# Moving two groups of transposes of an attention kernel in TensorE's order, with ScalarE and VectorE reordered to match

## What was changed

On TensorE, z of unit u + 1 is transposed ahead of the scores of u, and yn of u - 2 behind attention of u - 1. VectorE forms zT's low part first and masks and takes maxima in pairs. ScalarE normalizes y and rounds h one iteration later, at the iteration's start behind zT, and normalizes x ahead of modulating h.

```diff
 # ScalarE, iteration(u, p), behind evacuate_zT(u + 1)
+                if is_unit(u - 2):
+                    norm_y(u - 2)
+                if is_unit(u - 3):
+                    round_h(u - 3)
+                if is_unit(u + 2) and not is_iteration(u, 0):
+                    norm_x(u + 2)
                 if is_iteration(u, 2):
                     act.wait_ge(mod_ready, 1)
                 if is_unit(u - 2):
                     modulate_h(u - 2)
                     tanh_h(u - 2)
-                if is_unit(u + 2) and not is_iteration(u, 0):
-                    norm_x(u + 2)
                 if is_unit(u + 1):
                     evacuate_q(u + 1)
...
-                if is_unit(u - 1):
-                    norm_y(u - 1)
-                if is_unit(u - 2):
-                    round_h(u - 2)
...
 # VectorE, iteration(u, p)
-                if is_unit(u):
+                if is_iteration(u, 0):
+                    mask_scores(0, 0)
+                    silu_cond()
+                    find_max(0, 0)
+                    evacuate_zT(1)
+                    mask_scores(0, 1)
+                    find_max(0, 1)
+                else:
+                    if is_unit(u + 1):
+                        evacuate_zT(u + 1)
                     mask_scores(u, 0)
-                if is_iteration(u, 0):
-                    silu_cond()
-                if is_unit(u):
+                    mask_scores(u, 1)
                     find_max(u, 0)
-                if is_unit(u + 1):
-                    evacuate_zT(u + 1)
-                if is_unit(u):
-                    mask_scores(u, 1)
-                    find_max(u, 1)
-                    mask_scores(u, 2)
-                    mask_scores(u, 3)
-                if is_iteration(u, 0):
-                    place_k(1)
-                if is_unit(u):
-                    find_max(u, 2)
-                if is_unit(u + 1) and not is_iteration(u, 0):
+                    find_max(u, 1)
+                mask_scores(u, 2)
+                mask_scores(u, 3)
+                if is_unit(u + 1):
                     place_k(u + 1)
-                if is_unit(u):
-                    find_max(u, 3)
+                find_max(u, 2)
+                find_max(u, 3)
...
 # TensorE, iteration(u, p)
+                if is_unit(u + 1):
+                    transpose_z(u + 1)
                 if is_unit(u):
                     score(u)
-                if is_unit(u + 1):
-                    transpose_z(u + 1)
                 if is_iteration(u, 0):
                     first_values()
-                if is_unit(u - 2):
-                    transpose_y(u - 2)
                 if is_unit(u - 1):
                     attend(u - 1, 1 - p, 0)
                     attend(u - 1, 1 - p, 1)
+                if is_unit(u - 2):
+                    transpose_y(u - 2)
                 if is_iteration(u, 0):
                     transpose_cond()
```

More of the change, by code:

```diff
@@ L724, in round_last @@
                 nc.scalar.activation(last_hi[:, :, tokens], last_silu[:, :, tokens], ACT.Copy).then_inc(last_hi_ready, 1)
+            norm_y(LAST - 2)
+            round_h(LAST - 3)
             modulate_h(LAST - 2)
@@ L1333, in _ @@
             score(LAST)
-            transpose_y(LAST - 2)
             attend(LAST - 1, 1 - p, 0)
             attend(LAST - 1, 1 - p, 1)
+            transpose_y(LAST - 2)
             pe.wait_ge(v_staged, NU)
```

## What the kernel has to compute

```python
xn = layer_norm(x, norm_w, norm_b)
q, k = xn @ q_w + q_b, xn @ k_w + k_b              # 16 heads of 16
att = einsum('bnhl,bmhl->bnmh', q, k) + (1.0 - mask) * -1000000.0
att = softmax(att, axis=2)
v = (xn @ v_w + v_b) * mask
y = einsum('bnmh,bmhl->bnhl', att, v)
scale, shift = split(silu(emb) @ emb_w + emb_b, 2)
h = layer_norm(y, sb_norm_w, sb_norm_b) * (1.0 + scale) + shift
out = x + silu(h) @ out_w + out_b
```

## The kernel as it stood

| | |
|---|---|
| time, median of 3 runs | 420.83 us (418.53 to 421.05) |
| profiled execution, its own time / span | 421.18 us / 419.4 us |
| TensorE busy | 404.8 us (97%) |
| VectorE busy | 381.8 us (91%) |
| ScalarE busy | 310.3 us (74%) |
| GpSimd busy | 274.1 us (65%) |
| granted TensorE clock, mean | 0.988 |
| the chain that ended last | TensorE 88%, VectorE 6%, issue 3% |

### Profiler output for the unedited kernel

One profiled execution on the slowest core, in us unless ns is written; L12 is line 12 of the kernel. 1 busy time (PEld: TensorE's weight loads), 2 busy tenths in 40 slices (PEclk: granted clock), 3 DMA queues, 4 the chain that ended last, 5 costly groups with the idle time before them and its releaser, 6 DMA issues.

```text
span 419.4 us, 17715 instructions
## 1 busy us (share of the span) xinstructions
PE 404.8 (97%) x6471; PEld 379.3 (90%) x6471; DVE 381.8 (91%) x1054; ACT 310.3 (74%) x707; POOL 274.1 (65%) x335
## 2 busy tenths in 40 slices
PE   8989979999999999999999999999999999999966
PEld 6779969999999999999999999999999999999955
DVE  2697989999999999999999999999999999998895
ACT  3545777787878777888887777878877778786751
POOL 3145656767776767777666767777667676776671
PEclk9999999999999999999999999999999999999986
DMA  7422221232322222332322223232222222111202
GB/s 233 158 54 68 53 58 34 56 90 77 90 77 55 74 67 59 77 89 77 82 69 65 71 51 83 77 89 77 62 79 64 62 65 64 52 52 52 53 27 75
DMA packets 46594, 30.58 MB, mean 73 GB/s; under 512 B 11935, under 2 KB 45934, under 8 KB 46574
## 3 DMA queue, kind: packets, MB, share of 16 engines
q1 hardware_dynamic: 46560, 30.33, 26.9%
q10 hardware_dynamic: 14, 0.01, 0.0%
HBM read 13.02 MB, written 8.39 MB: 51 GB/s over the span
## 4 chain that ended last, share of the span: by engine, by line
PE 88%; DVE 6%; issue 3%; POOL 1%; DMA 1%; ACTq 0%; POOLq 0%; ACT 0%; DVEq 0%
PE proj L1117 22%; PE av_ps L1178 14%; PE s_all L1166 12%; PE proj L1141 10%; PE proj L1206 10%; PE s_all L1157 8%; PE proj L1109 4%; PE proj L1191 3%; DVE scores L874 2%; PE s_all L1233 1%; PE proj L1270 1%; DMA y_yn<-in_L_cond_v_b 1%; DVE score_max L884 1%; DVE k_blocks L863 1%; PE s_all L1206 0%
## 5 line engine op out<-in xcount | busy, mean ns | idle before, releaser
L446 POOL TENSOR_TENSOR scores<-scores,score_max 128x512 f32<-128x512 f32 x128 | 133.6, 1044 | 39.9 <-DVE score_max L884 39.9
L874 DVE TENSOR_TENSOR scores<-s_all,mask_bias 128x512 f32<-128x512 f32 x128 | 84.8, 683 | 14.6 <-PE s_all L1157 13.4
L884 DVE TENSOR_REDUCE score_max<-scores 128x8 f32<-128x512 f32 x128 | 86.9, 680 | 2.2
L617 ACT ACTIVATE h_half<-proj,shift,gain 128x64 f32<-128x64 f32 x240 | 74.0, 413 | 0.5 <-PE proj L1191 0.2
L606 ACT ACTIVATE probs_T<-s_all 128x512 f32<-128x512 f32 x128 | 69.5, 599 | 3.1 <-PE s_all L1166 3.1
L1178 PEld LDWEIGHTS av_ps<-v_blocks,probs_T 128*64 128x64 f32 x2048 | 62.6, 138 | 7.8 <-issue 5.9
L1178 PE MATMUL av_ps<-v_blocks,probs_T 128*64 128x34 f32 x2048 | 66.4, 225 | 2.1 <-DVE y_yn L902 0.7
L1166 PE MATMUL s_all<-ident,scores 128*128 128x128 f32 x512 | 66.6, 273 | 0.4 <-POOL scores L446 0.3
L1166 PEld LDWEIGHTS s_all<-ident,scores 128*128 128x128 f32 x512 | 57.5, 140 | 0.8 <-POOL scores L446 0.8
L454 POOL TENSOR_TENSOR h_lo<-h_silu,h_hi 128x512 fp32r<-128x512 f32 x31 | 39.6, 1276 | 27.5 <-ACT h_hi L627 27.5
L439 POOL TENSOR_TENSOR ln_rstd<-ln_var,minus_half 128x2 f32<-128x2 f32 x31 | 22.9, 739 | 52.1 <-DVE ln_var L923 52.1
(11 more groups left out here) (141 smaller groups left out, 859.3 us busy)
## 6 DMA issues: line engine op xcount, KB each, us to landing
v_blocks<-v_stage SPq DMA_DIRECT2D x128, 68.0 KB, 2.1
x_all<-in_x SPq DMA_DIRECT2D x32, 256.0 KB, 3.1
out_dram<-x_all SPq DMA_DIRECT2D x31, 256.0 KB, 2.2
mask_bias<-in_mask_BxS_ff SPq DMA_DIRECT2D x32, 64.0 KB, 2.9
w_emb<-in_L_cond_emb_w SPq DMA_DIRECT2D x1, 1024.0 KB, 7.8
probs_T<-in_L_cond_k_w SPq DMA_DIRECT2D x1, 256.0 KB, 3.3
probs_T<-in_L_cond_q_w SPq DMA_DIRECT2D x1, 256.0 KB, 4.5
probs_T<-in_L_cond_v_w SPq DMA_DIRECT2D x1, 256.0 KB, 5.8
```

What stands on the lines that cost most here:

```text
L446: pool.tensor_tensor(scores[:, b, :, :], scores[:, b, :, :], score_max[:, b, :].rearrange("p (j o) -> p j o", o=1).broadcast_to((P, J, N)) ...
L617: last = nc.scalar.activation(h_half[:, c, b, :], y_ps[:, c * UT + b * N:c * UT + (b + 1) * N], ACT.Identity, scale=gain[:, c, bass.ds(u * ...
L874: nc.vector.tensor_tensor(scores[:, b, :, :].rearrange("p (x r) m -> p x r m", x=2), s_all[:, :].rearrange("p (x t r m) -> p t x r m", x=H ...
L884: nc.vector.tensor_reduce(score_max[:, b, :], scores[:, b, :, :], AX.X, ALU.max)\
```

## Expected

The prediction took TensorE to bound the kernel, with no slack; a stall of 1.25 us in each of 29 units adds 36 us, the rest nothing, giving 457 us, 449 to 464 us in 8 cases of 10.

## On the chip

Change in run time: +7.8%.

The changed kernel takes 452.16 us (median of 4 runs, 450.51 to 452.30) against 420.42 us (median of 4): a ratio of 1.078, 95% interval 1.074 to 1.083. The profiled execution took 452.16 us, with a span of 450.4 us, 31.0 us more than before. TensorE is busy for 402.0 us, 89% of the span instead of 97%; the work of the other engines is what it was.

What follows compares the result with a forecast made beforehand.

Steps and rivals of the forecast that it cites:

- What bounds the kernel: In the loop TensorE is busy in all 11.90 us of a unit, so reordering wins almost nothing and stalls can't be made up.
- The wait on the bank: At Q's projection, TensorE stalls 1.1 to 1.5 us a unit until ScalarE empties the second projection bank; only K covers.
- The two handovers: Between yn's transposes, ScalarE's emptying and Q: two delays from engine to engine, 0 to 0.3 us each.
- The 2.08: Time in us from the start of yn's transposes until Q could start behind K's projection, with K starting after 0.55.
- The sum: Over the loop, 29 units times a stall of 1.25 us gives 36 us more, hence 457 us.
- the term of nothing for the rest: Earlier zT and masks in pairs only bring forward what was not waited for, so they change the time by nothing.
- The units: The stall ahead of Q falls in the 29 units from 2 to 30, 1.25 us each.
- The later h_lo and the maxima in pairs: GpSimd's later h_lo fits into the longer unit; VectorE's masks in pairs bring forward only what was not waited for.
- The other side: TensorE's full row hid modelled waits and K covers Q's wait: about 419 us; within 1% 3%, faster by over 1% 2%.

## Afterwards

### Why the prediction was right, and which steps were off

The main cause of the measured outcome: behind attention, yn's transposes fill the second projection bank of PSUM (`proj[1]`) so late that the projection of Q, which writes the same bank, waits 1.25 us in each unit for ScalarE's eight activations to empty it. That wait is 35.8 us in 29 units of the changed kernel and not there before. With this one move made in the kernel before, and all else as it was, the kernel took 456.6 us with 36.8 us of the same wait; with the changed order kept and the eight activations (2.48 us) that empty the bank replaced by two long ones (1.02 us, with the gain and shift of one sequence for all four), it took 418.35 us, against 420.44 us before.

- **What bounds the kernel.** It was said that TensorE, busy in all of the 11.90 us of a unit, had almost nothing to win by a new order and no slack to make a stall up. Right for the stall: TensorE's busy time in a unit stayed at 11.89 us and the unit grew to 13.13. The little that there was to win is 0.14 us a unit, told below under the sum. The page "Perfetto Trace Analysis" of the Trainium skill (section "Optimization Strategy") says to look on the engine that binds for gaps, and to the semaphore that ends each; here one gap of 1.25 us, ended by h_half, repeats in 29 units.
- **The wait on the bank.** It was said that Q would start 3.3 us behind the start of the transposes, where K's projection ends after 2.08, a stall of 1.1 to 1.5 us and 1.25 in the middle. Measured: 3.35 us (0.81 from the start of the transposes to ScalarE's start, 2.48 for the activations, 0.06 to Q), and an idle time of 1.25 us. The two handovers of 0 to 0.3 us each that were allowed for give 1.0 to 1.6 us, a little wider than was said. The 2.08 was too high: K starts 0.41 us behind the start of the transposes and not 0.55, the distance at which attention followed them before. With the two long activations, where Q waits for nothing, it starts 1.93 us behind the start of the transposes, so that the delay from start to start is 1.42 us, near the upper end; the idle time shows less of it because the ends of matmuls are modelled. The page "PSUM — Partial Sum Buffer" (the Trainium skill, section "Engine vs sequencer instructions") says that TensorE's products start and complete in program order; the trace agrees, as the score transposes behind Q start at 221.41, with Q itself 1.53 us ahead of them, although the GpSimd subtractions that they need had ended at 219.05.
- **The sum.** 29 x 1.25 = 36 us was forecast for the wait, and it measured 35.8 us. With the one move alone the kernel took 456.6 us, where the sum gives 457; that this is so close is partly luck, as by starts the delay is 1.42 us, and the first of the 29 costs nothing. With the whole change the time rose by only 31.7 us, to 452.2 and not the 457 that was named as likeliest. The step that failed is the term of nothing for the rest, that the earlier zT and the masks in pairs "only bring forward what was not waited for". The one move alone took 4.4 us more than the whole change: its unit is 13.29 us and not 13.13. By the two timelines most of these 0.16 us lie in the order of z and the scores: from the start of the output product to the start of K it is 5.72 us in that kernel and 5.58 in the changed one, without a wait on another engine in either. No run moved z alone.
- **The units.** The wait was counted in 29 units. It occurs in 29, but in the first of them it costs nothing: TensorE waited there for VectorE's w_out_lo before, 2.5 us, and 1.4 us in the changed kernel, and the scores of unit 3 start 2.2 us earlier in the changed kernel in spite of the wait.
- **The later h_lo and the maxima in pairs.** GpSimd's later h_lo was said to fit into the longer unit, and it did: the waits of weight loads on GpSimd's subtractions total 1.4 us. In the kernel with the two long activations, whose unit is 11.89 us, they total 8.2 us, and there GpSimd itself waits about 0.5 us a unit for the last two maxima, which VectorE now takes behind placing K. So VectorE's new order does hold something back; it is a second price, which the first one hides.
- **The other side.** That K might cover Q's wait after all would have needed a much shorter emptying, as the run with two activations shows. A cover between the two shrinks the wait as expected, but is not free: with half of attention (1.13 us) behind the transposes and the normalization of x behind the modulation of h, the wait fell to 0.22 us and the kernel took 428.4 us, as attention in two pieces reached K 0.30 us later.

### What to carry to other kernels

Where tiles share a bank in turn, lay out for each pair the time from the first write to the next writer's turn, and compare it with the write, the emptying and the handovers; here 3.35 us was needed, and the move cut what was there from 4.07 to 1.93 us. Work on another engine off the critical path becomes its limit when the cover on the binding engine is moved away, though no instruction is added. A wait that is counted per unit may cost nothing in the first units, where another engine binds.

### What had not been expected of the hardware

The same matmuls and transposes take a little different time by what stands next to them: with z's transposes directly behind the output product and the scores directly ahead of attention, the stretch from output product to K took 5.58 us and not 5.72, without a wait on another engine in either. The output product reached the next work after 1.51 us and not 1.60, z's transposes after 0.53 and not 0.59. With yn's transposes between its halves, attention reached K after 2.70 us and not 2.40; its weight loads then sat idle, with no wait that the profile shows, 61 times for 10.4 us in all and not 31 times for 5.3. TensorE's granted clock stayed at 1.00, the level of 2.4 GHz, through units with an idle stretch of 1.25 us in 13.13 us.
